# Keeping the gathered rows of a graph attention layer in SBUF, in a ring of 27 batches, instead of storing and reloading them

### Which function is being tuned?

```python
h = jnp.maximum(_layernorm(x, axis=-1), 0.0)
x_l = (h @ W_l.T + b_l).reshape(n, H, C)          # H = 4 heads, C = 32
x_r = (h @ W_r.T + b_r).reshape(n, H, C)
z = jax.nn.leaky_relu(x_l[src] + x_r[dst], 0.2)
e = jnp.einsum('ehc,hc->eh', z, att)
m = jax.ops.segment_max(e, dst, num_segments=n)
e = jnp.exp(e - m[dst])
denom = jax.ops.segment_sum(e, dst, num_segments=n)
alpha = e / (denom[dst] + 1e-16)
out = jax.ops.segment_sum(alpha[:, :, None] * x_l[src], dst, num_segments=n)
x = x + jax.nn.elu(out.reshape(n, H * C) + bias)
```

### What was edited?

The rows stay in SBUF from their gather to their weighted sum. The ring has 27 slots of one batch, laid over parts of five buffers (`G`, `SCR`, `AT`, `EI`) that are free in this layer. The DRAM tensor, its 104 stores and its 104 loads are gone. A gather into a used slot waits for the weighted sum of the batch 27 places earlier; and, since eight semaphores count the gathers, no gather runs more than eight batches ahead of the score loop. Slots 21 to 26 lie where the hidden radial features are, and wait until those are stored. One slot stands where the species row was, so the species row is loaded after the last weighted sum.

```diff
-ROWS_RING = 5
+ROWS_RING = 27
-        gathered_rows = dram("gathered_rows", [P, NV * D])
+        ROW_SLOTS = [(G, i * VB * D) for i in range(DEPTH)]
+        ROW_SLOTS += [(SCR, ROWS_AT + i * BATCH_W) for i in range(2)]
+        ROW_SLOTS += [(AT, RB_AT + i * BATCH_W) for i in range(6)]
+        ROW_SLOTS += [(EI, i * BATCH_W) for i in range(3 * VW // BATCH_W)]
+        ROW_SLOTS += [(AT, OHS_AT + DEPTH * BATCH_W)]
+        ROW_SLOTS += [(AT, SPECIES_AT + i * BATCH_W) for i in range(NPAD // BATCH_W)]
+        IN_RADIAL = len(ROW_SLOTS)
+        ROW_SLOTS += [(SCR, RADIAL_AT + i * BATCH_W) for i in range(RG * P // BATCH_W)]
+        GATHER_SEMS = 8
+        def gathered(j):
+            return f"rows_gathered{j % GATHER_SEMS}"
+        def rows_at(j):
+            return ROW_SLOTS[j % ROWS_RING]
...
-            def load_rows(j):
-                v, w = SB * j, SIZE[j] * D
-                sp.wait_ge(s(f"rows_stored{j % ROWS_RING}"), 16 * (j // ROWS_RING + 1))
-                if j >= BACK:
-                    sp.wait_ge(s("sum_done"), j - BACK + 1)
-                sp.dma_start(view(*back_rows(j), [[1, w]]), gathered_rows[:, v * D:v * D + w]).then_inc(s(f"rows_back{j % BACK}"), 16)
...
-                    sp.dma_start(view(AT, SPECIES_AT, [[1, NPAD]]).bitcast(I32), species.partition_broadcast(P)).then_inc(s("species_loaded"), 16)
...
-                            sp.wait_ge(s(f"rows_gathered{slot}"), 16 * hot_fetches(slot) + 16 * SB * (n // ROWS_RING) + 16 * SIZE[n])
-                            sp.dma_start(gathered_rows[:, n * SB * D:n * SB * D + w], score_rows(slot).rearrange("p a b -> p (a b)")[:, 0:w]).then_inc(s(f"rows_stored{slot}"), 16)
-                            for j in sums_at(n + 2):
-                                load_rows(j)
...
+                    sp.wait_ge(s("sum_done"), NS)
+                    sp.dma_start(view(AT, SPECIES_AT, [[1, NPAD]]).bitcast(I32), species.partition_broadcast(P)).then_inc(s("species_loaded"), 16)
...
             for k in range(NS):
-                i, m = k % ROWS_RING, k // ROWS_RING
+                if k == IN_RADIAL:
+                    pool.wait_ge(s("hidden_stored"), 16)
                 if k >= ROWS_RING:
-                    pool.wait_ge(s("z_read"), k - ROWS_RING + 1)
-                    pool.wait_ge(s(f"rows_stored{i}"), 16 * m)
+                    pool.wait_ge(s("sum_done"), k - ROWS_RING + 1)
+                if k >= GATHER_SEMS:
+                    pool.wait_ge(s("z_read"), k - GATHER_SEMS + 1)
...
             def weigh(j):
-                dve.wait_ge(s(f"rows_back{j % BACK}"), 16 * (j // BACK + 1))
                 dve.wait_ge(s("probs_ready"), i + 1)
-                rows = view(*back_rows(j), [[D, n], [C, HEADS], [1, C]])
+                rows = view(*rows_at(j), [[D, n], [C, HEADS], [1, C]])
```

More of the change, by code:

```diff
@@ L394, in gnn_program, with gathered_count, score_rows @@
         ROWS_AT = 2 * VB * D
-        RADIAL_AT = ROWS_AT + (ROWS_RING - DEPTH) * VB * D
+        RADIAL_AT = ROWS_AT + 2 * VB * D
         NEAR_AT = 5888
         assert RADIAL_AT + RG * P <= 7680 and NEAR_AT + DEPTH * VB * P // 2 <= SH * (NV + 1)
-        def score_rows(i):
-            return view(G, i * VB * D, [[D, SB], [1, D]]) if i < DEPTH else view(SCR, ROWS_AT + (i - DEPTH) * VB * D, [[D, SB], [1, D]])
+        SPECIES_AT = 0
+        RB_AT = (SH + 4) * (NV + 1)
+        OHS_AT = SPECIES_AT + NPAD + SPECIES * OUTW
+        BATCH_W = SB * D
+        ROW_SLOTS = [(G, i * VB * D) for i in range(DEPTH)]
[6 more added lines that the diff above has]
+        ROW_SLOTS += [(SCR, RADIAL_AT + i * BATCH_W) for i in range(RG * P // BATCH_W)]
+        assert len(ROW_SLOTS) == ROWS_RING and RB_AT + 6 * BATCH_W <= ROWS * (NV + 1)
+        assert OHS_AT + (DEPTH + 1) * BATCH_W <= NEAR_AT
+        GATHER_SEMS = 8
+        def gathered(j):
+            return f"rows_gathered{j % GATHER_SEMS}"
+        def gathered_count(j):
+            return 16 * hot_fetches(j % GATHER_SEMS) + 16 * SB * (j // GATHER_SEMS) + 16 * SIZE[j]
+        def rows_at(j):
+            return ROW_SLOTS[j % ROWS_RING]
+        def score_rows(j):
+            return view(*rows_at(j), [[D, SB], [1, D]])
         def near(i):
@@ L408, in gnn_program @@
         END_AT = 2 * NV * HEADS
[L409 to L413, removed]
         LAST_AT = 6848
@@ L454, in rows_of @@
             return bass.AP(t, first * width + offset + at, [[width, n]] + [list(d) for d in dims])
-        def back_rows(j):
-            return AT, RB_AT + j % BACK * SB * D
         PAD = 96
@@ L467, in OHS @@
         def OHS(j):
-            return view(AT, SPECIES_AT + NPAD + SPECIES * OUTW + j % DEPTH * SB * P, [[P, SB], [1, P]])
+            return view(AT, OHS_AT + j % DEPTH * SB * P, [[P, SB], [1, P]])
         self_exp = view(SCR, 0, [[1, 2 * HEADS * NBLK]])
@@ L616, in _ @@
                         sp.dma_start(wr1_s[8 * j:8 * j + 8, 8 * j:8 * j + 8], wr1.rearrange("(a q) c -> a q c", q=VB)[:, 0, 0:8]).then_inc(s("radial_loaded"), 16)
[L617 to L622, removed]
-                        if k >= DEPTH:
-                            n = k - DEPTH
-                            slot, w = n % ROWS_RING, SIZE[n] * D
-                            sp.wait_ge(s(f"rows_gathered{slot}"), 16 * hot_fetches(slot) + 16 * SB * (n // ROWS_RING) + 16 * SIZE[n])
-                            sp.dma_start(gathered_rows[:, n * SB * D:n * SB * D + w], score_rows(slot).rearrange("p a b -> p (a b)")[:, 0:w]).then_inc(s(f"rows_stored{slot}"), 16)
-                            for j in sums_at(n + 2):
-                                load_rows(j)
+                    for k in range(NS):
+                        if k >= DEPTH:
+                            sp.wait_ge(s("z_hot"), k - DEPTH + 1)
+                        w = SIZE[k] * P
+                        sp.dma_start(near(k % DEPTH)[:, 0:w], dst_in_block[k * SB * P:k * SB * P + w].partition_broadcast(P)).then_inc(s(f"near_in{k % DEPTH}"), 16)
                         if k == SP_HIDDEN:
@@ L705, in _ @@
             for k in range(NS):
-                i, m = k % ROWS_RING, k // ROWS_RING
+                if k == IN_RADIAL:
+                    pool.wait_ge(s("hidden_stored"), 16)
                 if k >= ROWS_RING:
-                    pool.wait_ge(s("z_read"), k - ROWS_RING + 1)
-                    pool.wait_ge(s(f"rows_stored{i}"), 16 * m)
+                    pool.wait_ge(s("sum_done"), k - ROWS_RING + 1)
+                if k >= GATHER_SEMS:
+                    pool.wait_ge(s("z_read"), k - GATHER_SEMS + 1)
                 for q in range(SIZE[k]):
                     v = SB * k + q
-                    pool.indirect_dma_start(score_rows(i)[:, q], None, tables[0],
-                                            bass.IndirectOffsetOnAxis(ap=src_idx[:, v:v + 1], axis=0)).then_inc(s(f"rows_gathered{i}"), 16)
+                    pool.indirect_dma_start(score_rows(k)[:, q], None, tables[0],
+                                            bass.IndirectOffsetOnAxis(ap=src_idx[:, v:v + 1], axis=0)).then_inc(s(gathered(k)), 16)
             pool.wait_ge(s("species_loaded"), 32)
@@ L1378, in rate @@
                 if k < NS:
-                    i, n = k % ROWS_RING, SIZE[k]
-                    dve.wait_ge(s(f"rows_gathered{i}"), 16 * hot_fetches(i) + 16 * SB * (k // ROWS_RING) + 16 * n)
+                    n = SIZE[k]
+                    dve.wait_ge(s(gathered(k)), gathered_count(k))
                     dve.wait_ge(s("z_made"), k + 1)
@@ L1383, in rate @@
                         dve.wait_ge(s("scored"), k - 1)
-                    dve.tensor_tensor(z(k, [[D, n], [1, D]]), view(PS, Z_PS, [[D, n], [1, D]]), score_rows(i)[:, 0:n], ALU.add).then_inc(s("z_read"), 1)
+                    dve.tensor_tensor(z(k, [[D, n], [1, D]]), view(PS, Z_PS, [[D, n], [1, D]]), score_rows(k)[:, 0:n], ALU.add).then_inc(s("z_read"), 1)
                 if 1 <= k <= NS:
@@ L1952, in weighted_sums @@
                     b = (word >> (5 * q)) & 31
-                    pe.matmul(PSF[:, bass.ds(b * P, P)], OHS(j)[:, q], view(AT, back_rows(j)[1] + q * D, [[1, D]]), start=False, stop=False, skip_group_check=True)
+                    pe.matmul(PSF[:, bass.ds(b * P, P)], OHS(j)[:, q], view(rows_at(j)[0], rows_at(j)[1] + q * D, [[1, D]]), start=False, stop=False, skip_group_check=True)
                     ins = pe.matmul(PSF[:, bass.ds(b * 8 + DENS, PAD)], OHS(j)[:, q], view(padded(j)[0], padded(j)[1] + q * PAD, [[1, PAD]]),
```

### What did one profiled run look like?

One profiled execution on the slowest core, in us unless ns is written; L12 is line 12 of the kernel. 1 busy time (PEld: TensorE's weight loads), 2 busy tenths in 40 slices (PEclk: granted clock), 3 DMA queues, 4 the chain that ended last, 5 costly groups with the idle time before them and its releaser, 6 DMA issues.

```text
span 2389.8 us, 36543 instructions
## 1 busy us (share of the span) xinstructions
PE 1647.0 (69%) x8603; PEld 1301.6 (54%) x8603; DVE 1761.2 (74%) x5233; ACT 1099.2 (46%) x2852; POOL 972.1 (41%) x949
## 2 busy tenths in 40 slices
PE   3766669999999844347666766766557576666666
PEld 2322268888889633246565666765335454444445
DVE  8999979989989686465666657675667666666656
ACT  2777758879889410013223222345333333333333
POOL 2100002112212025765666556520366666766661
PEclk9788879999999876657777766787677868778777
DMA  6456578778788333434444444431211111111111
GB/s 222 147 172 182 171 261 311 279 258 317 258 304 318 135 108 105 140 116 138 143 139 145 138 129 143 136 102 44 56 44 45 46 44 45 48 43 47 45 45 39
DMA packets 198005, 334.82 MB, mean 140 GB/s; under 512 B 27249, under 2 KB 140792, under 8 KB 187954
## 3 DMA queue, kind: packets, MB, share of 16 engines
q1 hardware_dynamic: 163344, 248.12, 31.5%
q0 software_dynamic: 33216, 83.52, 12.0%
q10 hardware_dynamic: 1250, 0.86, 0.1%
HBM read 251.42 MB, written 80.98 MB: 139 GB/s over the span
## 4 chain that ended last, share of the span: by engine, by line
PE 22%; DVE 21%; another core or an unknown queue 12%; issue 11%; DVEq 2%; ACT 2%; POOL 1%; SPq 1%; DMA 1%; ACTq 0%
PE PS L2060 7%; PE PS L1953 3%; PE PS L1929 3%; DVE RX L1645 3%; PE PS L1954 2%; DVE SCR L1384 2%; PE PS L2035 2%; DVE RX L1399 1%; DVEq L1645 1%; DVE SCR L1389 1%; DVE HOT_R L1210 1%; POOL G L724 1%; PE PS L1844 1%; DVE AT L1548 1%
## 5 line engine op out<-in xcount | busy, mean ns | idle before, releaser
L724 POOL DMA_INDIRECT G<-table,src_idx x415 | 421.1, 1015 | 354.4 <-DMA table<-RX 128.0
L2060 PE MATMUL PS<-SCR,OH 128*128 128x256 f32 x830 | 276.3, 496 | 149.1 <-DVE SCR L1682 107.1
L712 POOL DMA_INDIRECT G<-table,src_idx x252 | 262.7, 1042 | 268.9 <-DMA table<-RX 109.7
L1645 DVE TENSOR_TENSOR RX<-RX,PS 128x256 f32 x415 | 173.2, 417 | 226.1 <-remote 173.9
L1929 PE MATMUL PS<-RX,OH 128*128 x830 | 184.8, 384 | 210.8 <-DVE SCR L1384 85.2
L2060 PEld LDWEIGHTS PS<-SCR,OH 128*128 128x128 f32 x830 | 198.6, 249 | 201.4 <-DVE SCR L1682 114.9
L1929 PEld LDWEIGHTS PS<-RX,OH 128*128 128x128 f32 x830 | 156.5, 268 | 239.2 <-issue 236.5
L1844 PE MATMUL PS<-ALL_R 128*128 128x256 f32 (+3 forms) x2025 | 266.2, 288 | 25.9 <-DVE small L1189 10.9
L703 POOL DMA_INDIRECT HOT_R<-group_table,EI x56 | 61.8, 1104 | 514.3 <-PE PS L1850 261.4
L1844 PEld LDWEIGHTS PS<-ALL_R 128*128 128x128 f32 (+1 forms) x2025 | 251.1, 190 | 28.8 <-issue 13.1
L1953 PE MATMUL PS<-AT 128*128 128x128 f32 x830 | 220.7, 356 | 50.9 <-ACT AT L879 23.0
(11 more groups left out here) (407 smaller groups left out, 3631.2 us busy)
## 6 DMA issues: line engine op xcount, KB each, us to landing
ALL_R<-adjacency SPq DMA_DIRECT2D x72, 1600.0 KB, 7.5
adjacency<-ALL_R SPq DMA_DIRECT2D x26, 1600.0 KB, 7.9
AT<-gathered_rows SPq DMA_DIRECT2D x103, 256.0 KB
gathered_rows<-G SPq DMA_DIRECT2D x63, 256.0 KB
AT<-dst_in_block SPq DMA_DIRECT2D x103, 128.0 KB
G<-table,src_idx POOLq DMA_INDIRECT x667
gathered_rows<-SCR SPq DMA_DIRECT2D x40, 256.0 KB
table<-RX SPq DMA_DIRECT2D x10, 320.0 KB, 2.7
```

The costliest lines, as they stand in the source:

```text
L712: pool.indirect_dma_start(score_rows(i)[:, q], None, tables[0], bass.IndirectOffsetOnAxis(ap=src_idx[:, v:v + 1], axis=0)).then_inc(s(f"ro ...
L724: pool.indirect_dma_start(G[:, p, q, :], None, tables[i], bass.IndirectOffsetOnAxis(ap=src_idx[:, VB * k + q:VB * k + q + 1], axis=0)).the ...
L1645: dve.tensor_tensor(acc, acc, PS[:, q, 0:MSG], ALU.add).then_inc(s("added"), 1)
L2060: ins = pe.matmul(PS[:, q, 0:MSG], OH[:, p, q, :], view(SCR, M_AT + (p * VB + q) * MSG, [[1, MSG]]), start=True, stop=True)
```

### How long did it take before?

| | us |
|---|---|
| median of 3 runs | 2145.88 |
| lowest, highest | 2137.57, 2147.08 |
| span of the profiled execution | 2389.8 |
| busy in that span: TensorE, VectorE | 1647.0, 1761.2 |
| busy in that span: ScalarE, GpSimd | 1099.2, 972.1 |
| first and last batch of the score loop (line 1384) start | 917.9, 1597.6 |

### What did the forecast say?

GpSimd's gathers were taken to bound the attention loop (floor 520 us). Of 117 us removable waits, with at most 90 us to gain in a timed loop of 610, it took 55 us: 2092 us, between 2035 and 2142.

### What happened to the run time?

The kernel needs nearly the same time, 0.17% less.

The kernel after takes 2141.07 us (median of 20 runs), the kernel before 2143.89 us over its 20 runs. The ratio is 0.9983, with a 95% interval from 0.9976 to 0.9991: a gain of 0.17%, or about 3 us. The prediction was 2092 us; a time within 0.5% of the kernel before, which is what came, had been given a chance of 0.12.

What follows compares the result with a forecast made beforehand.

Steps and rivals of the forecast that it cites:

- GpSimd has the most work per batch: Attention loop: a batch of four gathers costs GpSimd 5.0 us, 104 batches 520 us; GpSimd is busy 86% with its gaps.
- TensorE and VectorE need less, but are chained to each other and will keep part of any gain: Attention loop: about 4.4 us TensorE and 4.2 us VectorE per 6.7 us step; of at most 90 us, 55 taken.
- GpSimd stood 62.0 and 42.2 us for the addition and 13.1 us for a store, and the change can take these 117 us away: Attention loop: GpSimd's waits for VectorE's addition to free a slot and for a store, 117 us, can go.
- Scaled, the loop lasts about 610 us in a timed run: Attention loop: 680 us in the trace, whose profiled execution was 244 us too long; scaled to 610 us, at most 90 to gain.
- A gather costs 1.25 us, so the floor is 520 us: Attention loop on GpSimd: 0.94 us per gather plus 0.30 us behind it; 104 batches of four set a 520 us floor.
- The wait for the sum 27 batches back seldom binds, since a sum comes at most 23 steps after its score: Gathers into used slots should seldom wait for weighted sums; if binding at each group start, a slower kernel was foreseen.
- The species row stays off the path: After the loop: the 1.6 MB species row, about 8 us to transfer, loads beside the norm and the projection.

### Why the prediction of 2092 us was wrong

**The main cause.** GpSimd issues the 415 gathers of the score loop one behind the other in both kernels, and the rest of the loop waits for them. The waits that the change was to take away stood in one profiled execution only. Profiled again, the unchanged kernel before spans 2139.3 us, its loop (from the first to the last addition of gathered rows on VectorE) takes 550.9 us in place of 679.7 us, and GpSimd waits in it only 6.1 us for slots and stores. After the change the loop takes 548.0 us. The store, the reload and the ring of five were already hidden behind GpSimd, so next to nothing was to be won, and 2.8 us came. That GpSimd sets the pace is shown by adding to its work: with 57 gathers more, whose rows nothing reads, the kernel before took 53.2 us longer.

**Step by step.**

- *GpSimd has the most work per batch.* Right. With 57 gathers added the kernel before took 2196.47 us and the kernel after 2197.03 us.
- *TensorE and VectorE need less, but are chained to each other and will keep part of any gain.* Right by the runs with fewer gathers: with 76 left out the kernel before took 2115.01 us and the kernel after 2107.19 us, 25.9 and 33.7 us less than the unchanged kernel, where GpSimd had some 103 us less to do (76 gathers at 1.35 us).
- *GpSimd stood 62.0 and 42.2 us for the addition and 13.1 us for a store, and the change can take these 117 us away.* This step failed. The waits belonged to the one profiled execution, which lasted 244 us longer than the timed ones. Over the whole loop it had 146.2 us of them; the second trace of the same kernel has 6.1 us. The change had almost nothing to take away.
- *Scaled, the loop lasts about 610 us in a timed run.* Wrong: 550.9 us. I spread the excess over the whole span in proportion. Of the 250.5 us between the two traces of this kernel 128.8 us sat in the score loop and 114.1 us in the convolution; up to the first gather the traces agree within 1.3 us (877.6 and 878.9 us).
- *A gather costs 1.25 us, so the floor is 520 us.* Too low. 0.94 us is the shortest gather; the mean in the kernel after is 435.9 us for 415, or 1.05 us, and with 0.30 us between two that is 1.35 us, or 561 us from the first gather to the last. (The loop of additions starts 32.5 us behind the first gather and ends 19.4 us behind the start of the last, so it can be shorter than that.) The first trace had it as well: between 1,200 and 1,300 us GpSimd was busy 64.69 us with 63 gathers, 1.03 us each. With the gaps that is 84% of the time, not the 86% that I wrote. The two errors, 610 and 520 us, together made 90 us of room where there was almost none.
- *The wait for the sum 27 batches back seldom binds, since a sum comes at most 23 steps after its score.* Right in the outcome: no pause before a gather is longer than 0.3 us in the kernel after. The reason was not enough, and there was luck in it. A gather may run eight batches ahead of the score, so up to 31 places can lie between the two. The wait does bind once GpSimd has less to do: with 76 gathers left out of the kernel after, GpSimd waited 61.5 us for those sums.
- *The species row stays off the path.* Right for the load, not quite for the conversion behind it. (Six of the 27 slots lie where the species row was, not one, and the ring lies over four buffers, not five, as the section on the change has it.) The row is asked for at 1516.6 us, lands after 6.1 us and is converted from 1522.8 us on; only GpSimd waits for it, which has nothing else to do then. But the conversion on GpSimd now falls on VectorE's pass at line 1594, which takes 3.45 us in place of 1.89 us.

The timeline of the kernel after, GpSimd and VectorE, and then VectorE's same pass in the second trace of before:

```profile
1522.81 2.85 POOL L716 CAST AT<-AT 128x3200 f32<-128x3200 int32 x1 [81.04 <-DMA AT<-in_species]
```

```profile
1523.96 3.45 DVE L1594 TENSOR_TENSOR HB<-HB,RX 128x1664 f32<-128x1664 f32 x1
```

```profile
1525.99 1.89 DVE L1594 TENSOR_TENSOR HB<-HB,RX 128x1664 f32<-128x1664 f32 x1
```

The last sum starts at 1516.3 us after the change and at 1518.3 us in the second trace of before; 1.56 of these 2.0 us go back at line 1594, and the convolution's first gather starts at 1566.7 us in both traces. In the kernel before the conversion ran inside the loop, at 1444.7 us, and there it made VectorE's pass at line 1389 last 3.12 us, where 0.68 us is usual. The Trainium skill, page "SBUF — State Buffer", section "Who interferes with whom", says that a VectorE instruction with two SBUF inputs contends with a GpSimd instruction that reads SBUF; both traces agree, at 1.56 and 2.44 us.

**What the first trace would have told.** Its long pauses name no work of the kernel as their cause. Around 1,398 us SyncE, ScalarE and VectorE all started again within 0.3 us, ScalarE after 10.73 us of idling, with releasers named "issue" or "remote":

```profile
1397.89 0.32 SPq L596 DMA_DIRECT2D AT<-gathered_rows  x1
1397.93 0.22 ACT L876 COPY means<-RX 128x32 f32<-128x32 f32 x1 [10.73 <-remote]
...
1398.19 0.69 DVE L1384 TENSOR_TENSOR SCR<-PS,SCR 128x512 f32<-128x512 f32 x1 [6.84 <-issue]
```

And the convolution, which stores and reloads no gathered rows and which the change leaves alone, showed 173.9 us of such waits on VectorE at line 1645. Both were to be seen before the prediction.

**What stays open.** What held that execution up was not found. Its trace shows more than waits: VectorE's small register instructions at line 1645, which took at most 45 and 57 ns in the second trace, took up to 708 and 701 ns in the first (the three figures behind the count are the shortest, the median and the longest in ns):

```profile
L1645 DVEq ALU_OP  x747: 2/45/708, 1716.3 to 2361.5; - x187
L1645 DVEq FUSED_REGOPS  x415: 3/57/701, 1716.4 to 2361.5; - x139
```

That the whole engine was held up, and not its data alone, is a guess from these rows. What sets the pace once gathers are left out was not isolated either. Where the 2.8 us between the medians come from is read from one trace of each kernel only (2.9 us in the loop, 2.0 us at the last sum, 1.56 us given back) and was not isolated by a run. The unchanged kernel itself had medians of 2143.89, 2140.90 and 2143.31 us on three occasions, so a difference of this size says something only between runs timed together, as the 20 and 20 were. Why one gather in a few lasts 1.3 us and more was not tested.

### What carries over to other kernels?

When the profiled execution is much longer than the timed ones, find where the excess sits before any wait of it is priced: compare a stretch that the change leaves alone, and look for pauses that end on several engines at once. Count the issue time of an engine by the mean of its instructions, gaps included, and not by the shortest one. If that sum fills the stretch, as 415 gathers at 1.35 us did here, then taking away transfers that run beside it frees bandwidth (54.4 MB) and no time; fewer gathers did help (25.9 us for 76 left out of the kernel before, 33.7 us together with the change), but far less than their 103 us. A resource that sets the pace can have others close behind it, so a gain from relieving it is bounded by the next one.

### What did the runs show of the hardware that was not expected?

- More traffic did not slow the gathers. In the same loop the kernel before moved 165 GB/s with a DMA share of 0.58, the kernel after 75 GB/s with 0.31; a gather took GpSimd 1.05 us on average in both.
- A gather's price depends a little on its surroundings: 1.05 us with 415 gathers and 1.03 us with 472 in the attention layer, and 0.98 us in the convolution. What changes it was not tested.
- An added gather cost 0.93 us and 0.98 us of the whole time (53.2 and 56.0 us for 57, the second against 2141.07 us of the kernel after), less than the 1.35 us that a gather takes GpSimd on average. In the kernel before the stretch from the first gather to the last grew by 65.2 us, and the last sum then started 11.8 us less far behind the last gather. A gather left out gave back 0.34 us before the change and 0.41 us after it (25.9 us for 76; and 33.7 us less the 2.8 us of the change itself), both against the kernel before timed beside them.
